# Convolutions taken in bands into the slots of the middle pipeline

### Which function is being tuned?

```python
def _gn(v, G=32, eps=1e-05):
    g = v.reshape(B_, G, C_ // G, H_, W_)
    m = jnp.mean(g, axis=(2, 3, 4), keepdims=True)
    s = jnp.var(g, axis=(2, 3, 4), keepdims=True)
    return ((g - m) / jnp.sqrt(s + eps)).reshape(v.shape)

def _L0_conv_ref(x, ...):
    s0, s1, s2 = jnp.split(x, NS, axis=1)
    s1 = _dwconv(s1 + s0, dw_w0, dw_b0)
    s2 = _dwconv(s2 + s1, dw_w1, dw_b1)
    x = jnp.concatenate([s0, s1, s2], axis=1)
    y = _ln(x_flat, ln1_g, ln1_b)
    ...                                  # channel attention on y, proj
    x_flat = x_flat + y
    ...                                  # z = _ln(x_flat); gelu(z @ dw @ uw + ub) @ dw @ uw + ub
    return jnp.transpose(x_flat + z, (0, 2, 1)).reshape(B, C, H, W)

x = x + _L0_conv_ref(_gn(x), ...)
t = _to_tokens(x)
t = t + _L1_attn_ref(_ln_t(t), ...)
t = t + _L1_ffn_ref(_ln_t(t), ...)
```

### Which lines change?

Phase 1 is gone, and so are the diagonal matrices. Its work stands in the slots of phase 2, in bands of 448 pixels by 128 partitions: one block of four images every 28 slots, a band every three slots. The slots now begin at -71 instead of -12. Each slot can have one load and one statistics operation of the block that comes next; normalizations on ScalarE; the additions of the splits on GpSimd, two a slot at most; three taps of each of the two convolutions on VectorE, in three pairs at three places of the slot, no band going to TensorE; and a product with a matrix of 1/96 that gives a band's channel means. For that, the three splits are added up on GpSimd first, so that one product of TensorE gives the mean (before: three, or two). Its result goes through the bank that also holds variances and links of the attention chains, so waits for its readers are added. Loads of the pipeline's input are by tile instead of by image. Rings: x3 goes from 21 to 15 tiles, y3 from 12 to 11.

```diff
-            diag = sb(early, "diag", [128, 2, 9, 128])
             setup(nc, d, packed, locals())
-            phase1(nc, locals())
...
-def phase1(nc, v):
...
-    XCI, XII, X3T, Y3T, RT = 3, 2, 21, 12, 16
+    XCR, XIR, X3T, Y3T, RT = 17, 5, 15, 11, 16
+    SXR, XBR, S0R, UR, CR, MR = 3, 2, 4, 3, 2, 2
+    BT = IB * TILES
+    FIRST_CONV = 40
+    BANDS = BLOCKS * TILES
...
-        SLOTS = range(-LT, TT + LF)
-        LAST = 3
+        G_DVE = ["aggr", "sq", "moment", "copy", "gsq", "gvar", "var", "shift"]
+        SLOTS = range(-FIRST_CONV - 31, TT + LF)
...
+        def band_at(s, off):
+
+            b, j = divmod(s + FIRST_CONV - off, BT)
+            return (TILES * b + j // 3, j % 3) if 0 <= b < BLOCKS and j < 3 * TILES else (None, None)
+
+        def block_at(s, off):
+            b, j = divmod(s + FIRST_CONV - off, BT)
+            return b if j == 0 and 0 <= b < BLOCKS else None
+
+        NORM, XSUM, CONV1, CSUM = -6, -5, 6, 10
+        STATS, GROUPS = -31, -10
...
+                    n, p = band_at(s - 1, STATS)
+                    if n is not None and 3 * n + p + SXR < 3 * BANDS:
+                        sp.wait_ge(st_ok, 3 * n + p + 1)
+                        load_stats(3 * n + p + SXR)
...
+                    n, p = band_at(s, NORM)
+                    if p == 1:
+                        t = n % TILES
+                        pool.wait_ge(normed[1], n + 1)
+                        tt(rows(pad[0], t), rows(pad[0], t), as_rows(s0[:, n % S0R, :]), ALU.add).then_inc(in0, 1)
+                    if p == 2:
+                        pool.wait_ge(normed[1], n + 1)
+                        tt(xb[:, n % XBR, 1, :], xb[:, n % XBR, 0, :], xb[:, n % XBR, 1, :], ALU.add).then_inc(xsum, 1)
+                        pool.wait_ge(normed[2], n + 1)
+                        pool.wait_ge(xsum, 2 * n + 1)
+                        tt(xb[:, n % XBR, 2, :], xb[:, n % XBR, 1, :], xb[:, n % XBR, 2, :], ALU.add).then_inc(xsum, 1)
+                    n, p = band_at(s, 3)
+                    if p == 0:
+                        t = n % TILES
+                        pool.wait_ge(tap[0], 9 * n + 9)
+                        pool.wait_ge(normed[2], n + 1)
+                        tt(rows(pad[1], t), rows(pad[1], t), as_rows(cv[0][:, n % CR, :]), ALU.add).then_inc(in1, 1)
+                    if p == 1:
+                        wait_n(pool, m_pe[1], n - UR + 1)
+                        tt(u[:, n % UR, :], s0[:, n % S0R, :], cv[0][:, n % CR, :], ALU.add).then_inc(usum, 1)
+                    n, p = band_at(s, CSUM - 1)
+                    if p == 0:
+                        pool.wait_ge(usum, n + 1)
+                        pool.wait_ge(tap[1], 9 * n + 9)
+                        tt(u[:, n % UR, :], u[:, n % UR, :], cv[1][:, n % CR, :], ALU.add).then_inc(csum, 1)
...
+                    for k, off, step in ((0, XSUM, 2), (1, CSUM, 0)):
+                        n, p = band_at(s, off)
+                        if p == step:
+                            act.wait_ge(m_pe[k], n + 1)
+                            if n >= MR:
+                                act.wait_ge(m_st[k], 16 * (n - MR + 1))
+                            ac(mrow[k][:, n % MR, :], sm_ps[0:IB, 0:T], ACT.Identity).then_inc(m_act[k], 1)
+                    n, p = band_at(s, NORM)
+                    if p is not None:
+                        b, t = divmod(n, TILES)
+                        act.wait_ge(xb_in[n % XBR], 64 * uses(n, XBR))
+                        act.wait_ge(g_dve, at(b, G_DVE, "shift"))
+                    if p == 0:
+                        if n >= S0R:
+                            act.wait_ge(s0_st, 64 * (n - S0R + 1))
+                        wait_n(act, usum, n - S0R + 1)
+                        ac(s0[:, n % S0R, :], xb[:, n % XBR, 0, :], ACT.Identity,
+                           bias=shift[:, 0:1], scale=rstd[:, 0:1]).then_inc(normed[0], 1)
+                        if b > 0:
+                            act.wait_ge(tap[0], 9 * TILES * (b - 1) + 9 * min(t + 2, TILES))
+                        ac(rows(pad[0], t), as_rows(xb[:, n % XBR, 1, :]), ACT.Identity,
+                           bias=shift[:, 1:2], scale=rstd[:, 1:2]).then_inc(normed[1], 1)
+                    if p == 1:
+                        if b > 0:
+                            act.wait_ge(tap[1], 9 * TILES * (b - 1) + 9 * min(t + 2, TILES))
+                        ac(rows(pad[1], t), as_rows(xb[:, n % XBR, 2, :]), ACT.Identity,
+                           bias=shift[:, 2:3], scale=rstd[:, 2:3]).then_inc(normed[2], 1)
...
+                def tap_of(k, s, off, kw):
+
+                    n, kh = band_at(s, off)
+                    if n is None:
+                        return
+                    t = n % TILES
+                    ready = (in0, in1)[k]
+                    if kw == 0:
+                        if kh == 0:
+                            if n >= CR:
+                                dve.wait_ge(cv_st[k], 64 * (n - CR + 1))
+                                dve.wait_ge((usum, csum)[k], n - CR + 1)
+                            dve.wait_ge(ready, n + 1)
+                        if kh == 2 and t < TILES - 1:
+                            dve.wait_ge(ready, n + 2)
+                    o, src = as_rows(cv[k][:, n % CR, :]), rows(pad[k], t, kh, kw)
+                    at_ = 3 * kh + kw
+                    wait_n(dve, tap[k], 9 * n + at_)
+                    if at_ == 0:
+                        ins = ts(o, src, taps[:, k, 0:1], tap_b[:, k:k + 1], ALU.mult, ALU.add)
+                    else:
+                        ins = stt(o, src, taps[:, k, at_:at_ + 1], o, ALU.mult, ALU.add)
+                    ins.then_inc(tap[k], 1)
+
+                def pair_of_taps(s, kw):
+                    tap_of(0, s, 0, kw)
+                    tap_of(1, s, CONV1, kw)
...
+                    pair_of_taps(s, 1)
...
+                    pair_of_taps(s, 2)
...
+                    n, p = band_at(s, STATS)
+                    if n is not None:
+                        k = 3 * n + p
+                        dve.wait_ge(sx_in[k % SXR], 64 * uses(k, SXR))
+                        if n % TILES == 0:
+                            wait_n(dve, g_dve, (n // TILES) * len(G_DVE) - len(G_DVE) + 1)
+                        nc.vector.bn_stats(stats[:, p, n % TILES, :], sx[:, k % SXR, :]).then_inc(st_ok, 1)
...
+                    pair_of_taps(s + 1, 0)
...
+                def rows_read(s):
+
+                    wait_n(pe, m_act[0], xsum_done(s))
+                    wait_n(pe, m_act[1], sum(1 for q in range(SLOTS[0], s + 1) if band_at(q, CSUM)[1] == 0))
...
+                    n, p = band_at(s, XSUM)
+                    if p == 2:
+                        wait(pe, n3_cp, s - 1)
+                        wait(pe, n2_cp, s)
+                        links_read(s, 3, b="mix")
+                        links_read(s, 1, b="raw", e="mix")
+                        links_read(s, 2, b="proj")
+                        wait_n(pe, m_act[1], csum_done(s))
+                        wait_n(pe, m_act[0], n)
+                        pe.wait_ge(xsum, 2 * n + 2)
+                        mm(sm_ps[0:IB, 0:T], const("image_mean"), xb[:, n % XBR, 2, :], start=True, stop=True).then_inc(m_pe[0], 1)
+                    n, p = band_at(s, CSUM)
+                    if p == 0:
+                        wait(pe, n3_cp, s - 1)
+                        wait(pe, n2_cp, s)
+                        links_read(s, 3, b="mix")
+                        links_read(s, 1, b="raw", e="mix")
+                        links_read(s, 2, b="proj")
+                        wait_n(pe, m_act[0], xsum_done(s))
+                        wait_n(pe, m_act[1], n)
+                        pe.wait_ge(csum, n + 1)
+                        mm(sm_ps[0:IB, 0:T], const("image_mean"), u[:, n % UR, :], start=True, stop=True).then_inc(m_pe[1], 1)
...
                         wait(pe, n3_cp, s - 1)
+                        rows_read(s)
                         links_read(s, 1, b="raw", e="mix")
                         links_read(s, 2, b="proj")
                         variance(hi2[:, :], lo2[:, :]).then_inc(n2_var, 1)
```

More of the change, by code:

```diff
@@ L98, in constants @@
     k["w2_rows"] = (r < G2 * QGROUPS)[:, None] * 1.0
-    early = [n for n in k if n[:5] in ("group", "w1_me", "w2_me", "image")]
+    early = [n for n in k if n[:5] in ("w1_me", "w2_me")]
     at, where = 0, {}
@@ L692, in phase2 @@
     LT, LG, LF = 12, 11, 11
-    XCI, XII, X3T, Y3T, RT = 3, 2, 21, 12, 16
+    XCR, XIR, X3T, Y3T, RT = 17, 5, 15, 11, 16
[3 more added lines that the diff above has]
+    BANDS = BLOCKS * TILES
+    taps, tap_b = v["taps"], v["tap_b"]
     ctx = ExitStack()
     with ctx:
-        xc = sb(ctx, "xc", [CM, XCI * N])
-        xin = sb(ctx, "xin", [CM, XII * N])
+        pad = [sb(ctx, f"pad{n}", [128, PAD, PAD]) for n in range(2)]
+        sx = sb(ctx, "sx", [128, SXR, T])
+        xb = sb(ctx, "xb", [128, XBR, 3, T])
+        s0 = sb(ctx, "s0", [128, S0R, T])
```

(104 more changed lines are left out.)

343 lines of the change are left out of this document (97 added, 246 removed).

### What does the profiler show before the change?

One profiled execution on the slowest core, in us unless ns is written; L12 is line 12 of the kernel. 1 busy time (PEld: TensorE's weight loads), 2 busy tenths in 40 slices (PEclk: granted clock), 3 DMA queues, 4 the chain that ended last, 5 costly groups with the idle time before them and its releaser, 6 DMA issues. The chain is left out here.

```text
span 2541.7 us, 37062 instructions
## 1 busy us (share of the span) xinstructions
PE 2215.7 (87%) x12204; PEld 1406.8 (55%) x12204; DVE 1580.6 (62%) x2775; ACT 1303.4 (51%) x1650; POOL 1254.1 (49%) x1035
## 2 busy tenths in 40 slices
PE   3466767369999999999999999999959999999994
PEld 2122222246666667666666667666627666666642
DVE  3478676235565566655665566554424577999988
ACT  0121221026666656666665666666512477777784
POOL 0123312225555555555555555554424587988952
PEclk9988888569999999999999999999965699999997
DMA  2355352401112211222112211210021111333335
GB/s 64 76 135 120 78 128 51 98 1 39 28 34 54 56 34 37 53 56 53 31 40 53 56 34 37 53 34 18 14 71 39 37 37 53 105 95 99 96 93 174
DMA packets 60495, 156.51 MB, mean 62 GB/s; under 512 B 12309, under 2 KB 53850, under 8 KB 53978
## 3 DMA queue, kind: packets, MB, share of 16 engines
q1 hardware_dynamic: 60314, 154.21, 23.3%
HBM read 96.98 MB, written 57.19 MB: 61 GB/s over the span
## 5 line engine op out<-in xcount | busy, mean ns | idle before, releaser
L866 POOL TENSOR_TENSOR root<-var,consts 112x4 f32<-112x4 f32 x112 | 114.0, 1018 | 380.4 <-DVE var L1034 380.4
L1190 PE MATMUL hid_ps<-mid_y,up 98*128 98x448 f32 x672 | 284.1, 559 | 9.0 <-DVE mid_y L1016 6.2
L1251 PE MATMUL yz_ps<-h,down 128*97 128x448 f32 x672 | 274.4, 544 | 1.0 <-DVE x L1040 0.9
L870 POOL TENSOR_TENSOR lo<-sq,hi 97x448 bf16<-97x448 f32 x112 | 115.9, 1035 | 202.8 <-ACT hi L925 202.8
L930 ACT ACTIVATE sq<-x 97x448 f32<-97x448 f32 x112 | 64.7, 577 | 274.7 <-DVE x L1068 274.7
L1474 DVE TENSOR_REDUCE g_top<-g_pre_ps 128x1 f32<-128x1344 f32 x105 | 163.5, 1557 | 67.3 <-PE g_pre_ps L1502 67.2
L1391 POOL TENSOR_TENSOR g_root<-g_var,consts 112x4 f32<-112x4 f32 x105 | 194.9, 1857 | 5.1 <-DVE g_var L1464 5.1
L1093 PEld LDWEIGHTS x_ps<-consts,root 112*97 112x97 f32 x1344 | 167.6, 166 | 49.6 <-issue 45.1
L914 ACT ACTIVATE h<-hid_ps 128x1344 f32<-128x1344 f32 x112 | 144.6, 1291 | 96.5 <-PE hid_ps L1190 95.7
L1381 POOL TENSOR_SCALAR g_h_cut<-g_h 128x448 f32<-128x448 f32 x105 | 144.9, 1380 | 96.8 <-ACT g_h L1422 94.3
L1093 PE MATMUL x_ps<-consts,root 112*97 112x112 f32 x1344 | 187.5, 262 | 3.5 <-POOL root L884 2.9
(11 more groups left out here) (249 smaller groups left out, 5535.2 us busy)
## 6 DMA issues: line engine op xcount, KB each, us to landing
p_x<-in_x SPq DMA_DIRECT2D x48, 392.0 KB, 11.7
xc<-conv_stream SPq DMA_DIRECT2D x16, 1176.0 KB
xin<-in_x SPq DMA_DIRECT2D x16, 1176.0 KB
ffn_stream<-x SPq DMA_DIRECT2D x105, 168.0 KB
g_x<-ffn_stream SPq DMA_DIRECT2D x105, 168.0 KB
g_xf<-ffn_stream SPq DMA_DIRECT2D x105, 168.0 KB, 2.7
out<-g_o SPq DMA_DIRECT2D x105, 168.0 KB, 2.5
conv_stream<-p_conv SPq DMA_DIRECT2D x32, 392.0 KB
```

Source lines behind the costliest of these rows:

```text
L870: tt(lo2[:, :], sq2[:, :], hi2[:, :], ALU.subtract).then_inc(n2_lo, 1)
L1190: last = mm(hid_ps[:, m, 0:T], up[:, 128 * m:128 * m + 128], y2[0:CX, :], start=True, stop=True)
L1251: last = mm(y_ps[0:CM, 0:T], down[:, m, :], h[:, m, :], start=(m == 0), stop=(m == HB - 1))
```

### How long did it take before?

| what | value |
| --- | --- |
| time, median of 3 runs | 2540.72 us (2540.24 to 2545.21) |
| time of the profiled execution | 2543.48 us |
| span of its profile | 2541.7 us, mean granted clock 0.918 |
| busy in the span: PE, DVE, ACT, POOL | 2215.7, 1580.6, 1303.4, 1254.1 us |
| PE, DVE, ACT, POOL busy in 200 to 360 us (phase 1) | 116.73, 127.07, 26.98, 37.93 of 160 us |
| the same in 900 to 1100 us (phase 2, all slots full) | 199.79, 119.18, 124.84, 106.68 of 200 us |
| statistics of 128x448, DVE | 612 ns each |
| elementwise addition of 97x448 f32, POOL | 1138 ns each |
| idle POOL stretch before line 866 in one slot | 3.31 us |

### Faster or slower?

Faster: a run takes 3.9% less time than it did.

The kernel became faster: 2443.22 us median of 4 runs (2439.04 to 2445.07) against 2542.97 us (2540.24 to 2546.26), a ratio of 0.9606 with a 95% interval of 0.9593 to 0.9619. The profiled execution took 2442.63 us, with a span of 2440.7 us and a mean granted clock of 0.934.

What follows compares the result with a forecast made beforehand. The old first stage was taken as bound by vector taps and waits, the steady stage as filled by TensorE; 2541 - 245 (earlier start) + 10 (warm-up) + 75 (steady stage) = about 2380 us, range 2310 to 2460 us.

Steps and rivals of the forecast that it cites:

- the start: Ahead of the pipeline: with setup, the first transpose starts near 210 us instead of 458 us, 245 us earlier.
- the statistics: Ahead of the pipeline: 50 us for 21 slots of statistics, then 15 us for group chain and first normalizations.
- The taps fit into VectorE's idle stretches of a full slot: Steady stage: tap pairs of 1.16 us go into three idle stretches, statistics into the fourth; a slot loses about 0.3 us.
- A tap of 448 elements takes about 0.58 us: VectorE's convolution taps: about 0.58 us each, with 90 us for the first block's convolutions ahead of the pipeline.
- The twelve warm-up slots lose some 10 us: Warm-up slots ahead of the steady stage: they now carry taps too and lose some 10 us.
- 42 mean products at 0.99 us, and 75 us for the whole steady stage: Steady stage: row-mean products add 42 us on TensorE; with bank waits and GpSimd-VectorE contention, 75 us in all.
- The way to the other side: Some 75 slots: taps lengthen each by more than 3.2 us; at 3.5 us, 2568 us; chance of slower 0.08.

### Why was the prediction right, and where its terms were off?

The forecast was 2380 us, faster, with a range up to 2460 us; measured were 2443.22 us, 100 us less than before, where 160 us had been expected. Three terms were off, all of them to the hopeful side: 18 us in the start, 9 us in the warm-up slots and 32 us in the full slots, 59 us together, which is what the traces fall short of the forecast by. Part of what was missed was covered by luck: the statistics had been priced some 5 us and the products 11 us too dear, as shown below.

**The main cause.** The kernel is faster because three of the four blocks of convolution work now run beside the full slots of the middle pipeline, where VectorE, GpSimd and ScalarE had waits, instead of in a stage of their own. With the same bands put ahead of the pipeline for all four blocks, the kernel took 2661.8 us (one run), 120 us slower than before the change; with the overlap it takes 2443.2 us. Work in bands is not itself the gain: a block alone costs 114 us that way, against 88 us in the old stage. The gain of the traces is 208 us up to the first addition of a full slot (549.2 to 341.6 us), less 107 us that the full slots grew.

**The taps fit into VectorE's idle stretches of a full slot.** Right in the main. With taps of both convolutions and no product a slot grew by 0.6 us in the mean of 18, and by 0.8 us without the first slot, which the kernel before ran at a granted clock of 0.60 (0.3 us had been forecast); with those of one convolution by 0.2 us. With eight of nine taps cut to an eighth of their length, 75 of the 107 us stayed; of the 32 us that came back, 20 us were in the slots with mean products.

**A tap of 448 elements takes about 0.58 us, by the old tap of 2240 elements at 2.65 us.** This term was mis-sized, and it is the one that made the start late. A tap takes 0.64 us while GpSimd does nothing, but 0.82 us in the mean ahead of the pipeline, as it and GpSimd's additions hold each other up. With the additions cut to an eighth the taps fell to 0.65 us and the stretch from 128.2 to 105.3 us. The stretch to the first transposes had been put at 90 us and was 120 us (111.8 to 231.7); statistics and group chain had been put at 65 us after a setup of 50 us, and took 60 us after one of 51.6 us (14.5 us of them waiting for GpSimd to clear the padded images). So the transposes began 227 us earlier, not 245. The Trainium skill, "SBUF — State Buffer", section "Who interferes with whom", states that a VectorE instruction with two inputs in SBUF contends with a GpSimd instruction that reads SBUF, and one with at most one doesn't, outside the modes that take both ports. The trace agrees: 3.08 us for 128x3 values in the first form beside GpSimd, 0.46 us for three instructions in the second; the addition that closes a slot's second half, with one input in PSUM, took 0.684 us in the mean of 112 in both kernels. One tensor is not always enough: the tap that adds the bias to 448 elements, with one tensor in SBUF and two scalars per partition, took 1.01 us beside GpSimd's additions and 0.48 us with these cut.

**The twelve warm-up slots lose some 10 us.** Too little. From the first transposes to the first addition it was 90.9 us before and 109.9 us after, so 19 us.

**42 mean products at 0.99 us, and 75 us for the whole steady stage.** The sum was too low by 32 us, and this is the term that was off by most. The products were 34 in these slots and 0.92 us each, 31 us, so their own time was even put too high; the other eight came ahead of the first full slot. What was priced too low, or not at all, were two things.

First, the waits at the bank that the products share with the variances and the links. The 28 slots with products (32 of them) grew by 65.8 us, over twice the products' own 29 us; with the products cut to 8 columns 47.8 us were left, so the rest is not their length. A second product waits for ScalarE's read of the first (1.07 us), and a product beside a link, a small product of an attention chain in the same bank, waits for VectorE's copy behind a pair of taps that GpSimd holds (1.76 us). These waits are read from the traces; no run took them away. After the second of these stops the granted clock was 0.55 for two microseconds and 0.80 for four more, and the product took 1.65 us; the four such slots in which the clock fell lost 18.9 us. With GpSimd's additions cut, the 28 slots gave back 19 us with no change to the products.

Second, the two slots with a block's group statistics: 26.9 us. In the first of them two tiny operations on two tensors took 4.13 us instead of 0.32 us, TensorE stood for 4.54 us ahead of its largest group of products, and its granted clock then was 0.50 for nine microseconds, so that six products took 4.85 us instead of 2.52 us. With the operations in a one-tensor form alone, 17.9 us were left, since the taps behind them were held in their place (4.02 us). With the steps also moved away from that point, 12.4 us, while the slots just before and after the first one lost some 3 us more. The Trainium skill, "TensorE: Matmul & The Clock Gate", section "What's actually happening", states that the gate knows a full and a half rate only, and sets it by how busy TensorE has been; the 0.50 after the stop and the 1.00 in the slot that had none agree.

**The way to the other side, 3.2 us more in each of some 75 slots.** It did not come. The full slots grew by 107.0 us, and nearly two thirds of that lie in 17 slots: the two group slots and the fifteen that hold a product beside a link had 68.2 us of it.

What stays open: with either VectorE's or GpSimd's part of the convolutions cut, the stretch ahead of the pipeline stopped at 105 us both times; VectorE's wait for the loads of the statistics grew from 7.3 us to 11.7 us (additions cut) and 22.1 us (taps cut), but whether that sets the 105 us was not tried.

### What carries over to other kernels?

Work moved into the waits of a full pipeline is paid for by what it makes TensorE wait for: a shared bank, a copy that now stands behind other work in its engine's order. Price each new product by its slot (here 2.1 us, 65.8 over 32, for 0.92 us of product, with what the taps of the same slots lose) and not by its own time. Where GpSimd is busy, an elementwise operation of VectorE on two SBUF tensors can be held through several of its instructions, even one of 128x3 values (3.08 us), so keep it out of places that TensorE waits for. A form with one tensor and a scalar per partition went through unheld on 128x1 values (0.46 us for three), but on 448 elements it took 1.01 us instead of 0.48 us, and the next operation on two tensors takes over the wait (4.02 us).

### What was not expected of the hardware?

- A VectorE operation on 128x3 values took 3.08 us beside GpSimd: it waited through three GpSimd instructions in a row, not only through the one that was running. In the kernel with GpSimd's additions cut the same operation took 0.98 us, through one. What decides between the two is open.
- GpSimd loses too. A subtraction of 97x448 took as little as 1.03 us and up to 2.36 us in the slots with convolutions, and the small power of 112x4 values took 1.36 us in the mean there and 1.04 us after them.
- A stop of 1.76 us, with TensorE busy for all the rest of the 11 us before (9.71 us of work), was followed by a granted clock of 0.55 and a product of 1.65 us instead of 0.92 us.
- In the kernel with GpSimd's additions cut, a stop of TensorE of 2.49 us ahead of its six products was followed by a granted clock of 0.50 (391 to 396 us), and the slot was about as long as with a stop of 4.54 us, 22.9 against 23.3 us: in these two slots it mattered less how long the stop was than that the clock fell.
